# Bias rows moved from GpSimd and DRAM to VectorE, first factors ahead of x, four output transfers

**Trace summary.** How to read it: one execution, slowest core, us unless ns; L and a number is a source line. 1 busy time by engine, 2 the same in 40 slices (tenths; PEclk the granted TensorE clock), 3 DMA queues, 4 the chain that set the end, 5 groups by cost and what they waited for, 6 DMA issues and landing times.

```text
span 73.9 us, 956 instructions; the slowest of 8 cores (72.5 to 73.9 us)
## 1 busy us (share of the span) xinstructions
PE 69.2 (94%) x322; PEld 56.7 (77%) x322; DVE 42.1 (57%) x74; ACT 30.2 (41%) x53; POOL 34.9 (47%) x58
## 2 busy tenths in 40 slices
PE   5999999999999999999999999999999999699930
PEld 2358888888888888888888888888888888599920
DVE  0075689969829229149496198598033153964720
ACT  5236269298823523357642636310003030324730
POOL 3708788886877879899995000000003007700000
PEclk9999999888888888999999999999999999999999
DMA  0979999999998410000000002100000450000044
GB/s 1 229 198 251 212 292 314 309 282 344 303 314 298 180 44 0 0 0 4 0 0 1 0 0 9 9 0 0 0 0 0 29 78 0 0 0 0 0 142 142
DMA packets 3957, 7.36 MB, mean 100 GB/s; under 512 B 624, under 2 KB 2304, under 8 KB 3952
## 3 DMA queue, kind: packets, MB, share of 16 engines
q1 hardware_dynamic: 3408, 6.82, 29.1%
q0 software_dynamic: 544, 0.49, 6.1%
HBM read 6.78 MB, written 0.53 MB: 99 GB/s over the span
## 4 chain that ended last, share of the span: by engine, by line
PE 91%; DVE 3%; ACT 1%; issue 0%
PE p_down L375 6%; PE p_down L373 6%; PE p_down L374 6%; PE p_mix L508 5%; PE p_gate L416 5%; PE p_gate L417 5%; PE p_up L420 5%; PE p_gate L420 5%; PE p_up L417 4%; PE p_up L416 4%; PE p_down L380 4%; PE p_gate L373 3%; PE p_gate L374 3%; PE p_gate L375 3%; PE p_da L373 3%; PE p_da L375 3%
## 5 line engine op out<-in xcount | busy, mean ns | idle before, releaser
L675 DVE TENSOR_TENSOR sg<-sg,p_up 128x512 f32<-128x512 f32 x8 | 5.5, 687 | 12.0 <-PE p_up L375 12.0
L304 POOL DMA_INDIRECT mix<-w,rows x8 | 9.4, 1176 | 2.4 <-issue 2.1
L617 DVE TENSOR_TENSOR c_l<-raw_c,c_h 128x896 fp32r<-128x896 f32 (+3 forms) x11 | 9.1, 840 | 1.7 <-ACT c_h L563 1.7
L563 ACT CAST c_h<-raw_c 128x896 fp32r<-128x896 f32 (+3 forms) x11 | 8.0, 733 | 3.6 <-DMA raw_c<-w_c 3.6
L360 POOL DMA_DIRECT2D c_row<-c_dram x1 | 0.6, 587 | 16.7 <-DMA c_dram<-c_tok 16.7
L586 ACT ACTIVATE sg<-p_gate 128x512 f32<-128x512 f32 x8 | 4.8, 598 | 8.2 <-PE p_gate L375 6.4
L590 ACT CAST h_h<-sg 128x512 fp32r<-128x512 f32 x8 | 5.0, 621 | 7.7 <-DVE sg L675 5.7
L373 PE MATMUL p_down<-h_h,d_h 128*128 128x512 f32 x16 | 6.2, 390 | 0.0
L375 PE MATMUL p_down<-h_l,d_h 128*128 128x512 f32 x16 | 6.2, 390 | 0.0
L374 PE MATMUL p_down<-h_h,d_l 128*128 128x512 f32 x16 | 6.2, 389 | 0.0
L679 DVE TENSOR_TENSOR h_l<-sg,h_h 128x512 fp32r<-128x512 f32 x8 | 5.7, 716 | 0.0
(11 more groups left out here) (222 smaller groups left out, 178.9 us busy)
## 6 DMA issues: line engine op xcount, KB each, us to landing
raw_c<-w_c SPq DMA_DIRECT2D x6, 448.0 KB
raw_d<-w_d SPq DMA_DIRECT2D x2, 576.0 KB
raw<-w SPq DMA_DIRECT2D x1, 640.0 KB
raw_x<-x_fm SPq DMA_DIRECT2D x2, 256.0 KB, 3.6
raw_c<-w_c SPq DMA_DIRECT2D x2, 192.0 KB, 6.3
raw_a<-w_a SPq DMA_DIRECT2D x2, 128.0 KB, 3.4
raw_c<-w_c SPq DMA_DIRECT2D x2, 128.0 KB, 4.6
raw_c<-w_c SPq DMA_DIRECT2D x1, 256.0 KB, 5.7
```

Of the source, the lines that this page charges most:

```text
L304: nc.gpsimd.indirect_dma_start(out=mixed[:, g, :], out_offset=None, in_=table, in_offset=bass.IndirectOffsetOnAxis(ap=rows[:, k, g:g + 1], ...
L563: nc.scalar.copy(hi, raw).then_inc(s_hi, 1)
L617: nc.vector.tensor_tensor(lo, raw, hi.bitcast(F32), ALU.subtract).then_inc(s_lo, 1)
L675: nc.vector.tensor_tensor(sg[:, c % 2], sg[:, c % 2], p_up[c % 2][:], ALU.mult).then_inc(s_h, 1)
```

**Starting point.**

| | before |
|---|---|
| device time, median of 3 | 75.61 us (75.53 to 75.77) |
| the profiled execution, its own time | 75.64 us |
| its span, slowest core | 73.9 us (cores 72.5 to 73.9) |
| TensorE busy | 69.2 us (94%) |
| VectorE, ScalarE, GpSimd busy | 42.1, 30.2, 34.9 us |
| VectorE idle ahead of `dam` (L695) | 2.94 us |
| two 128x256 subtractions on VectorE: `x_l` (L634), `m_l` (L714) | 1.87 us, 0.98 us |

**Task.**

```python
def _L0_cond_ref(x, Wg, Wu, Wd, Ag, Bg, Au, Bu, Ad, Bd, adapter_indices):
    gate = _lora_linear(x, Wg, Ag, Bg, adapter_indices)
    up = _lora_linear(x, Wu, Au, Bu, adapter_indices)
    h = jax.nn.silu(gate) * up
    return _lora_linear(h, Wd, Ad, Bd, adapter_indices)
# _lora_linear(x, W, A, B, i) = x W + (x A[i]) B[i], rank 16, 8 adapters
x = x + _L0_cond_ref(x, ..., itok_B_0_7)                       # 256 -> 1024 -> 256
x = x + _L1_cond_ref(x, itok_B_0_7, L1_cond_weights, fside_8xS_0)
#   per sample: 'bct,bcd->bdt' with a 32x32 matrix over the 32 positions, plus a bias
x = x + _L2_cond_ref(x, itok_B_1_198, L2_cond_weights)         # the same, 200 matrices, no bias
x = x + _L3_cond_ref(x, W, A, Bm, scalings, itok_B_0_6)        # linear plus scaled adapter, 256 -> 256
```

**Patch.** The factors `a` of each half of the features are loaded and split ahead of `x`, and their low part is multiplied ahead of x's low part. There are 8 warm-up products in place of 9. The third gather (the transposed layer-2 matrices) is gone; VectorE transposes the gathered ones. The bias rows no longer pass DRAM: VectorE transposes `c_tok`, masks it and splits it into `c_st`, between the `mt` copies and `dam`. The output leaves in four transfers of 128 KB, the last one issued by ScalarE.

```diff
@@ -53,10 +53,8 @@
 BLOCKS = 3
 BR = BLOCKS * POS
-OUT = ((0, 1), (1, 2), (2, 4))
-
 BY_DVE = 2
-WARM, WARM_SHORT = 9, 3
+WARM, WARM_SHORT = 8, 3
 def build(nc, x_fm, idx, w_a, w_c, w_d, w_3, w_1, w_2t, w_2, scal, c_dram, out):
@@ -89,7 +87,7 @@
         with nc.sbuf_tensor("raw_a", [P, KC, 2, AR], F32) as raw_a:
             pass
-        c_row = sb("c_row", [BR, TOK])
+        c_hot = sb("c_hot", [POS, GROUPS, SPG, POS])
         with nc.sbuf_tensor("rs", [P, 2, D], F32) as rs:
             pass
         c_st = sb("c_st", [BR, TOK], F32R)
@@ -136,8 +134,8 @@
         mix1 = sb("mix1", [P, GROUPS, L1_COLS])
         mix2 = sb("mix2", [P, GROUPS, POS])
-        mix3 = sb("mix3", [P, GROUPS, POS])
         w1_t = sb("w1_t", [P, GROUPS, POS])
+        w2_t = sb("w2_t", [P, GROUPS, POS])
         both = sb("both", [P, 2, GROUPS, POS])
         w1_r = sb("w1_r", [P, 2, GROUPS, POS], F32R)
         w2_r = sb("w2_r", [P, GROUPS, 2, POS], F32R)
@@ -147,8 +145,8 @@
         c_tok = sb("c_tok", [P, GROUPS])
         a1 = sb("a1", [P, 1])
         rs_h, rs_l = (sb(f"rs_{s}", [P, 2, D], F32R) for s in "hl")
-        hot_s = sb("hot_s", [BR, SPC])
-        c_hot = sb("c_hot", [BR, TOK])
+        hot_s = sb("hot_s", [P, SPC])
+        c_rows = sb("c_rows", [P, GROUPS, POS])
         r_st = sb("r_st", [BR, D], F32R)
@@ -167,13 +165,11 @@
         d_x = [sem(f"d_x{k}") for k in range(KC)]
         d_a = [sem(f"d_a{k}") for k in range(KC)]
-        d_cw, d_cr = sem("d_cw"), sem("d_cr")
         d_c0k = [sem(f"d_c0k{k}") for k in range(KC)]
         d_c1b, d_idx, d_scal, d_w3, d_out = sem("d_c1b"), sem("d_idx"), sem("d_scal"), sem("d_w3"), sem("d_out")
         d_c = [sem(f"d_c{c}") for c in range(CH)]
         d_d = [sem(f"d_d{f}") for f in range(KC)]
         d_w1 = [sem(f"d_w1{g}") for g in range(GROUPS)]
-        d_w2t = [sem(f"d_w2t{g}") for g in range(GROUPS)]
         d_w2 = [sem(f"d_w2{g}") for g in range(GROUPS)]
         s_pool, s_ones, s_mask, s_block8 = (
@@ -194,8 +190,8 @@
         s_w3i, s_rs, s_both, s_bp, s_cst = (sem(n) for n in ("s_w3i", "s_rs", "s_both", "s_bp", "s_cst"))
-        s_zero, s_w1t, s_diag, s_prod, s_prodsum, s_prodr, s_mt = (
-            sem(n) for n in ("s_zero", "s_w1t", "s_diag", "s_prod", "s_prodsum", "s_prodr", "s_mt"))
+        s_zero, s_wt, s_hot, s_crow, s_chot, s_chi, s_diag, s_prod, s_prodsum, s_prodr, s_mt = (
+            sem(n) for n in ("s_zero", "s_wt", "s_hot", "s_crow", "s_chot", "s_chi", "s_diag", "s_prod", "s_prodsum", "s_prodr", "s_mt"))
         def chunk(c, a, b):
@@ -215,7 +211,7 @@
             return (d_x[k], 16, raw_x[:, k], x_h[:, k], x_l[:, k])
-        pieces = {"x0": x_half(0), "a0": first_factor(0), "c0k0": first_chunk(0), "x1": x_half(1), "a1": first_factor(1),
+        pieces = {"a0": first_factor(0), "x0": x_half(0), "c0k0": first_chunk(0), "a1": first_factor(1), "x1": x_half(1),
                   "c0k1": first_chunk(1), "c1b": chunk(1, GATE, BG), "c0": chunk(0, BG, CHUNK), "c1": chunk(1, BG, CHUNK)}
         for c in range(2, CH - 1):
             pieces[f"c{c}"] = chunk(c, 0, CHUNK)
@@ -244,8 +240,8 @@
         @block.sync
         def _(sp):
             for k in range(KC):
+                sp.dma_start(raw_a[:, k], w_a[:, k]).then_inc(d_a[k], 16)
                 sp.dma_start(raw_x[:, k], x_fm[:, k]).then_inc(d_x[k], 16)
-                sp.dma_start(raw_a[:, k], w_a[:, k]).then_inc(d_a[k], 16)
                 sp.dma_start(by_half(raw_c[:, 0, GATE:BG], k), by_half(w_c[0][:, GATE:BG], k)).then_inc(d_c0k[k], 16)
             sp.dma_start(raw_c[:, 1, GATE:BG], w_c[1][:, GATE:BG]).then_inc(d_c1b, 16)
             for c in range(2):
@@ -256,13 +252,13 @@
             for f in range(KC):
                 sp.dma_start(raw_d[:, f], w_d[f]).then_inc(d_d[f], 16)
-            for a, b in OUT:
-
-                sp.wait_ge(s_yo, b - (b > BY_DVE))
-                if b > BY_DVE:
+            for g in range(GROUPS - 1):
+                if g == BY_DVE:
                     sp.wait_ge(s_yo_dve, 1)
-                sp.dma_start(out[a * P:b * P, :].rearrange("(g p) f -> p g f", p=P), yo[:, a:b]).then_inc(d_out, 16)
-            sp.wait_ge(d_out, 16 * len(OUT))
+                else:
+                    sp.wait_ge(s_yo, g + 1)
+                sp.dma_start(out[g * P:(g + 1) * P, :], yo[:, g]).then_inc(d_out, 16)
+            sp.wait_ge(d_out, 16 * GROUPS)
         @block.gpsimd
         def _(pool):
@@ -299,14 +295,14 @@
             w_2_rows = w_2.rearrange("n (k d) -> (n k) d", d=POS)
-            for k, mixed, table, landed in ((0, mix1, w_1, d_w1), (1, mix2, w_2t, d_w2t), (1, mix3, w_2_rows, d_w2)):
+            for k, mixed, table, landed in ((0, mix1, w_1, d_w1), (1, mix2, w_2_rows, d_w2)):
                 for g in range(GROUPS):
                     nc.gpsimd.indirect_dma_start(
                         out=mixed[:, g, :], out_offset=None, in_=table,
                         in_offset=bass.IndirectOffsetOnAxis(ap=rows[:, k, g:g + 1], axis=0)).then_inc(landed[g], 16)
-            const(nc.gpsimd.tensor_scalar(hot_s[:], idx_f[0:BR, SPC:2 * SPC], q_iota[0:BR], None, ALU.is_equal))
+            nc.gpsimd.tensor_scalar(hot_s[:], idx_f[:, SPC:2 * SPC], q_iota[:], None, ALU.is_equal).then_inc(s_hot, 1)
             const(nc.gpsimd.memset(ident[:], 0.0))
             const(nc.gpsimd.affine_select(out=ident[:], in_=ident[:], compare_op=ALU.not_equal, fill=1.0, base=0,
                                           pattern=[[-1, P]], channel_multiplier=1))
@@ -334,17 +330,12 @@
             pool.wait_ge(s_a1, 1)
             nc.gpsimd.tensor_scalar(rs[:, 1], raw_3[:, B3:B3 + D], a1[:], scal_p[:], ALU.mult, ALU.mult).then_inc(s_rs, 1)
-            for g in range(GROUPS):
-                pool.wait_ge(d_w1[g], 16)
-                pool.wait_ge(d_w2t[g], 16)
-            nc.gpsimd.tensor_tensor(bias_p[:, :, 0:POS], mix2[:], mix1[:, :, POS + 1:], ALU.mult).then_inc(s_bp, 1)
+            pool.wait_ge(s_wt, 2)
+            nc.gpsimd.tensor_tensor(bias_p[:, :, 0:POS], w2_t[:], mix1[:, :, POS + 1:], ALU.mult).then_inc(s_bp, 1)
             nc.gpsimd.tensor_copy(bias_p[:, :, POS], mix1[:, :, POS]).then_inc(s_bp, 1)
             one = ident32[:].unsqueeze(1).to_broadcast([P, GROUPS, POS])
-            for g in range(GROUPS):
-                pool.wait_ge(d_w2[g], 16)
-            const(nc.gpsimd.tensor_tensor(both[:, 1], mix3[:], one, ALU.add))
-            pool.wait_ge(s_w1t, 1)
+            const(nc.gpsimd.tensor_tensor(both[:, 1], mix2[:], one, ALU.add))
             const(nc.gpsimd.tensor_tensor(both[:, 0], w1_t[:], one, ALU.add))
             nc.gpsimd.tensor_copy(w1_r[:, 0], both[:, 0]).then_inc(s_both, 1)
             nc.gpsimd.tensor_copy(w2_r[:, :, 0], both[:, 1]).then_inc(s_both, 1)
@@ -352,21 +343,6 @@
             nc.gpsimd.tensor_tensor(w1_r[:, 1], both[:, 0], w1_r[:, 0].bitcast(F32), ALU.subtract).then_inc(s_both, 1)
             nc.gpsimd.tensor_tensor(w2_r[:, :, 1], both[:, 1], w2_r[:, :, 0].bitcast(F32), ALU.subtract).then_inc(s_both, 1)
-            pool.wait_ge(s_c, 1)
-            with nc.allow_non_contiguous_dma(reason="512 words, once"):
-                pool.dma_start(c_dram.rearrange("g p -> p g"), c_tok[:]).then_inc(d_cw, 16)
-            pool.wait_ge(d_cw, 16)
-            pool.wait_ge(s_lo, n_split("rs"))
-            pool.dma_start(c_row[:], c_dram.rearrange("(o g) p -> o (g p)", o=1).to_broadcast([BR, TOK])).then_inc(d_cr, 16)
-            pool.wait_ge(d_cr, 16)
-            const(nc.gpsimd.tensor_tensor(c_hot[:].rearrange("p (s t) -> p s t", t=POS),
-                                          c_row[:].rearrange("p (s t) -> p s t", t=POS),
-                                          hot_s[:].unsqueeze(2).to_broadcast([BR, SPC, POS]), ALU.mult))
-            const(nc.gpsimd.tensor_copy(c_st[:], c_hot[:]))
-            low = slice(POS, 2 * POS)
-            nc.gpsimd.tensor_tensor(c_st[low], c_hot[low], c_st[low].bitcast(F32), ALU.subtract).then_inc(s_cst, 1)
-            pool.wait_ge(s_cst, 1)
-
         @block.tensor
         def _(pe):
             def three(psum, w_h, w_l, m_h, m_l, start, stop):
@@ -379,16 +355,16 @@
                 def one(u, w, x, start=False, stop=False):
                     return nc.tensor.matmul(p_xa[u][:], w[:, k, u], x[:, k], start=start, stop=stop)
-                pe.wait_ge(s_hi, n_split(f"a{k}"))
+                pe.wait_ge(s_hi, n_split(f"x{k}"))
                 pe.wait_ge(s_xhi, k + 1)
                 for u in range(2):
                     one(u, a_h, x_h, start=k == 0)
+                pe.wait_ge(s_lo, n_split(f"a{k}"))
+                for u in range(2):
+                    one(u, a_l, x_h)
                 pe.wait_ge(s_lo, n_split(f"x{k}"))
                 for u in range(2):
-                    one(u, a_h, x_l)
-                pe.wait_ge(s_lo, n_split(f"a{k}"))
-                for u in range(2):
-                    last = one(u, a_l, x_h, stop=k == KC - 1)
+                    last = one(u, a_h, x_l, stop=k == KC - 1)
```

(20 more changed lines are left out.)

**Estimate beforehand.** TensorE, busy 94% of the span, was taken as the bound. Last stage 0.3 to 0.7, tail 0.45 and front 0 to 0.2 us sum to 0.75 to 1.35; 0.85 us was taken: 74.75 us, between 74.2 and 75.5 us.

**After the run.** New time over old: 0.9949, so faster.

| | before | after |
|---|---|---|
| device time, median of 20 runs | 75.79 us | 75.37 us |
| ratio after/before | | 0.9949, interval 0.9924 to 0.9974 |
| span of the profiled execution | 73.9 us | 73.2 us (cores 70.8 to 73.2) |
| VectorE, GpSimd busy | 42.1, 34.9 us | 43.9, 26.8 us |

The change makes the kernel 0.5% faster, 0.4 us. 0.85 us had been forecast, from the 75.61 us of the first three runs.

The account below looks back on a forecast made before the run.

Parts of the forecast that it names:

- a stall at the last stage: x_l subtractions at the last stage: bias rows moved to VectorE return up to 0.74 us, about 0.3 us on the other long core.
- a shorter tail: Output end: last transfer 128 KB, issued by ScalarE behind its own copy, landing in 1.8 instead of 2.3 us; 0.45 us taken.
- the front: Kernel start: one warm-up product less, x and factors swapped; 0 to 0.2 us counted as won.
- the work fitted into the idle time: VectorE ahead of dam: 2.9 us idle, about what the bias rows' seven small operations should need.
- the transfers might share the engines: Tail: group 2's transfer may still share the engines with the last one; no separate size given.
- swapping x and the factors leaves the bytes in front of the later one the same: Front loads: on a core waiting 1.38 us for its second pieces, the swap wins nothing.
- one warm-up product less: Front: saves 0.41 us at the low clock, but a real product then runs at that clock; 0.2 us at most won.
- its strongest way to the other side: Front: x lands behind factors, TensorE idles, next twelve products take 0.41 instead of 0.31 us; 76.3 us; slower overall 0.08.

**Why the prediction of 74.75 us was wrong in its size.**

The way was right and the size was not: 0.85 us were forecast from a stall at the last stage (0.3 to 0.7 us), a shorter tail (0.45 us) and the front (0 to 0.2 us); the kernel became 0.4 us faster. The gain is the stall at the last stage; what was missing of the forecast is the front, which lost where it was to win, and the tail, which gave a part of what it was to give.

**The main cause of the gain is that GpSimd no longer works beside VectorE at the last stage. This step held.** While GpSimd made the bias rows, two 128x256 subtractions of VectorE took 1.87 us, and TensorE waited 0.74 us for them on one long core and 0.28 us on another. With the rows made by VectorE in its idle time ahead of `dam` the pair takes 0.76 us, and from the last layer's first product to the last output copy every core needs 8.22 us; before, the two long cores of the trace needed 9.21 and 8.76 us. With the bias rows alone moved the same 8.22 us came out on all six cores with the full clock, and with them left on GpSimd (only the output transfers changed) six of eight cores needed 8.45 to 9.19 us. On two cores of the kernel before GpSimd was done early, and there the pair took 0.76 us and the stretch 8.22 us as well. Over all executions on one chip, the bias rows alone took the mean core from 72.18 to 71.59 us. For the late core the stage is 0.54 us shorter, more than the 0.3 us that had been reckoned from its wait of 0.28 us: the wait shown begins only when the product before it has left the pipeline, and the product behind it started 0.44 us later than after the change (2.24 us into the stage against 1.80 us). That the work fitted into the idle time held as well: 2.8 us of operations ahead of `dam` against 2.9 us of idle time. The Trainium skill, GPSIMD Engine Reference, section Specifications, has GpSimd's SBUF interfaces shared with VectorE, with contention for VectorE instructions that have two SBUF inputs. The subtraction reads two tiles (`x` and `x_h`), and the traces agree, with 0.76 us alone and 1.22 to 2.24 us beside GpSimd's work.

**The tail was taken too large.** It was reckoned as the difference between landings, 2.3 us for 256 KB and 1.8 us for 128 KB. But the last 128 KB, issued by ScalarE while the third transfer was under way, took 2.0 us, and from the last copy to the end it went from a median of 2.59 us to 2.46 us: 0.13 us, and 0.16 us on the late cores. With the four transfers alone it was 2.46 us too. On that chip the kernel with three transfers and the bias rows moved took 2.69 to 2.85 us (median 2.78), which would make the gain 0.3 us, still under 0.45 us. That the transfers might share the engines had been said and then not priced. The Trainium skill, DMA: Bandwidth & Descriptors, section Anatomy of one DMA (which has the GpSimd path), puts the fixed part of a transfer at about 2 us. Here a whole transfer of 128 KB took 1.8 us, so the fixed part is less; that halving the bytes of the last one took off only 0.3 us of 2.3 us agrees with a time that is mostly fixed.

**The front was given the wrong sign. This is the step that failed most.** It was argued that swapping x and the factors leaves the bytes in front of the later one the same, so nothing is lost, and that one warm-up product less wins up to 0.2 us. The bytes are the same, but the later piece is not as early. With x (256 KB) first its split began at 3.84 us on the median core and that of the factors at 4.25 us; with the factors (128 KB) first, theirs began at 3.13 us and that of x at 4.71 us, on three cores between 5.46 and 5.92 us. The first product, which needs both, went from 4.94 to 5.17 us on the median core and to 6.38 us on the one that then ended last. There TensorE had idled 1.80 us. The next six products took 1.65 us, and those behind them ran at the lower level: the granted clock was 0.92 between 6 and 8 us, 0.50 between 8 and 10 us and 0.73 between 10 and 12 us. In all 1.7 us were lost on that core (its chunk 1, the second of the eight chunks, began at 13.57 us, of which 6.38 us is the first product's start and 5.48 us the 24 products at full clock). The prediction had named this as its strongest way to the other side (x lands behind the factors, TensorE idles, its clock is low) and had left it out of the sum; it hit some cores, and the slowest core is the one that counts. It had also priced it too low for a core that it hits: 0.41 against 0.31 us for a product, where the products follow each other 0.43 us apart at the lower level and 0.23 us at the upper one. The 0.31 us was the busy time of two products halved, with the pipeline's end in it. The Trainium skill, TensorE: Matmul & The Clock Gate, Part 1, has the clock gated down when TensorE idles; the trace agrees in kind, with the granted clocks just given, though not every long wait was followed by many slow products: of the eleven cores, in all traces together, whose first product came after 5.85 us, seven lost 1.55 to 1.98 us to the lower level and four 0.08 to 0.50 us.

Between the two late cores the terms add up so: the last stage gave 0.24 us more than the 0.3 us reckoned for such a core, the tail 0.29 us less than 0.45 us, the front lost 0.26 us where 0.1 us had been counted as won, and the middle gave 0.15 us that had not been counted, as the late core before had run a little longer there. That is 0.59 us between these two cores in place of 0.85 us, and the median of the executions says 0.4 us. So the time came to lie near the forecast in part by luck: the too small stall and the middle hid some of what the front and the tail lacked.

That it was the order of the loads, and not the shorter warm-up, rests on how often cores are late. In the traces 14 of 32 cores began after 5.5 us with the factors first against 5 of 56 with x first, and the latest start of chunk 1 was 13.44 us against 12.52 us, the mean of four and of seven traces. Over all executions on two chips of the kernels with the other changes in place, 22 of 102 cores took 72.5 us or more with the factors first and 20 of 228 with x first. Restoring nine warm-up products while the factors stayed ahead left the latest core where it was, at 13.17 and 13.45 us. But a late core came with x first as well, in three traces of seven (13.20 to 13.31 us): once by the first half's factors, split only from 5.42 us on, once by the second half's factors at 9.06 us and once by the second half of x at 9.57 us. The order raises the odds; it isn't the only source.

**What stays open.** No experiment gave a ratio that stands clear of 1: the kernel with x first again was at 0.9952 (0.986 to 1.004) of the kernel before, that with x first and nine warm-up products at 1.0006 (0.991 to 1.010), that with the bias rows alone at 0.9953 (0.989 to 1.002). That x ahead of the factors would be faster than the changed kernel is therefore what the fronts of the traces and the spans of single cores say, and is not shown in the time. In the traced execution before, four cores ran at a mean granted clock of 0.96; the clocks behind the 75.79 us of the comparison are not on record, and in twelve executions of it beside the experiments, with every core at 0.99 or more, the kernel before took 73.94 to 75.43 us. How much of the 0.4 us is that clock is open. Cores with the full clock on one chip say that a gain is left without it: a mean span of 72.26 us before and 71.75 us after the change. Why the second piece in the queue lands 1 us or more later on some cores wasn't tried, nor what two waits of 1.03 and 1.31 us in the middle of one core's run, with x first, waited for.

**What to carry to other kernels.**

Ahead of a product that needs two loads, look at when the later one lands on every core, not at how many bytes are in front of it; here the large piece first and the small one behind it gave fewer late starts than the other way round. The time of eight cores is that of the one that was starved, so a saving on the typical core (0.1 us: with x first, eight warm-up products in place of nine brought the median core's chunk 1 from 11.42 to 11.32 us) can't pay for a late start that hits four cores in ten. Work on GpSimd beside two-input VectorE operations on the path is not free though it is off the path: 0.5 to 1.5 us for a pair of subtractions that takes 0.76 us alone.

**What the runs showed of the hardware that was not expected.**

A 128 KB load and a 256 KB load, issued 0.44 us apart on one queue, were not ready at the same distance in both orders: the second was ready to be split 0.4 us behind the first with the large one first (3.84 and 4.25 us at the median core, the second waiting in part for ScalarE) and 1.6 us behind with the small one first (3.13 and 4.71 us).

From chunk 1 on the changed kernel is nearly without spread: 49.0 to 49.1 us to the last layer on all eight cores, so nearly all of the difference between them, 70.8 to 73.2 us, arises in the first 13 us. It isn't always so: with x first one core with the full clock needed 51.9 us for that stretch.
